# Head norms from one bank of sums, and value products and pieces woven into the projection loop

## What was changed

In a0, the squares are multiplied by `members` (128 x 32 for each of four steps), which puts the head sums of four steps into four bands of 32 rows of one PSUM bank; Ln and Exp work on 128 x 512 for four steps, two groups of four steps in a row, and a second small product (`carry`, by the transposed `members`, 32 rows deep) spreads the inverse roots over the 128 rows of each step, where `head` reads them from PSUM. The orders of TensorE, ScalarE and VectorE are rewritten: the cut of a step is spread over three turns of the loop, and steps 8 to 15 are brought two at a time during steps 0 to 3. In all three projections the values are made between the steps (`values_at`) instead of behind them (in a0 they were partly between), and the first fetch of the attention's operands stands after the ninth store (b1: the seventh).

```diff
...
-            hg, eps, blocks = ph.sb("hg", [P, 1]), ph.sb("eps", [P, 1]), ph.sb("blocks", [P, P])
-            sq, qn = ph.sb("sq", [P, 2 * nm, CH]), ph.sb("qn", [P, 2 * nm, CH])
-            pr = ph.psum("pr", [P, nm, CH])
+            hg, eps = ph.sb("hg", [P, 1]), ph.sb("eps", [P, 1])
+            members, spread = ph.sb("members", [P, 4, 32]), ph.sb("spread", [P, P])
+            sq, inv = ph.sb("sq", [P, 2 * nm, CH]), ph.sb("inv", [P, NCH, CH])
+            ps, pb = ph.psum("ps", [P, 2, CH]), ph.psum("pb", [P, 2, CH])
         vectors_in, first_set = ph.sem("vectors_in"), ph.sem("first_set")
         projected, biased, squared, summed, logged, inverted, headed, cast1, rest1, cast2, cut = (
             ph.sem(n) for n in ("projected", "biased", "squared", "summed", "logged", "inverted", "headed",
...
+        def values_at(n):
+            late = nm if rms else 0
+            return range(max(n - late, 0) * NT // (N - late), max(n + 1 - late, 0) * NT // (N - late))
         def free(eng, n):
...
-                fetch_at = (2 if rms else 3) * nm
+                fetch_at = 2 * nm + 1
...
-                    pool.memset(blocks[:, :], 1.0).then_inc(blocked, 1)
-                    view = blocks[:, :].rearrange("p (h e) -> p h e", e=dh)
+                    pool.memset(members[:, :, :], 1.0).then_inc(blocked, 1)
+                    view = members[:, :, :]
                     pool.wait_ge(blocked, 2)
                     pool.affine_select(out=view, in_=view, compare_op=ALU.is_ge, fill=0.0, base=0,
-                                       pattern=[[-dh, P // dh], [0, dh]], channel_multiplier=1).then_inc(blocked, 1)
+                                       pattern=[[0, 4], [-dh, 32]], channel_multiplier=1).then_inc(blocked, 1)
                     pool.wait_ge(blocked, 3)
                     pool.affine_select(out=view, in_=view, compare_op=ALU.is_ge, fill=0.0, base=dh - 1,
-                                       pattern=[[dh, P // dh], [0, dh]], channel_multiplier=-1).then_inc(blocked, 1)
+                                       pattern=[[0, 4], [dh, 32]], channel_multiplier=-1).then_inc(blocked, 1)
                     for n in range(N):
                         pool.wait_ge(biased, n + 1)
...
-                def sums(n):
+                def turn_members():
+                    pe.wait_ge(blocked, 4)
+                    pe.transpose(ps[:, 1, 0:P], members[:, :, :].rearrange("p m h -> p (m h)"), ident[:, :]).then_inc(turned, 1)
+                def sums(g):
+                    if g == 1:
+                        pe.wait_ge(spread_ok, 1)
+                    if g >= 2:
+                        pe.wait_ge(logged, g - 1)
+                    for m in range(nm):
+                        n = g * nm + m
+                        pe.wait_ge(squared, n + 1)
+                        pe.matmul(ps[32 * m:32 * m + 32, g % 2, :], members[:, m, :], sq[:, slot(n), :],
+                                  start=True, stop=True).then_inc(summed, 1)
+                def carry(n):
                     g, m = n // nm, n % nm
-                    if n == 0:
-                        pe.wait_ge(blocked, 4)
-                    if m == 0 and g:
-                        pe.wait_ge(logged, g)
-                    pe.wait_ge(squared, n + 1)
-                    pe.matmul(pr[:, m, :], blocks[:, :], sq[:, slot(n), :], start=True, stop=True).then_inc(summed, 1)
+                    pe.wait_ge(inverted, g + 1)
+                    if n >= 2:
+                        pe.wait_ge(headed, n - 1)
+                    rows = slice(32 * m, 32 * m + 32)
+                    pe.matmul(pb[:, n % 2, :], spread[rows, :], inv[rows, g, :], start=True, stop=True).then_inc(carried, 1)
                 def value(t):
...
                 if rms:
+                    turn_members()
                     group(project, 0)
-                    for g in range(1, NCH):
-                        group(project, g)
-                        group(sums, g - 1)
-                    for t in range(0, 4):
-                        value(t)
-                    group(sums, NCH - 1)
-                    for t in range(4, NT):
-                        value(t)
+                    group(project, 1)
+                    sums(0)
+                    sums(1)
+                    project(2 * nm)
+                    project(2 * nm + 1)
+                    for n in range(N):
+                        carry(n)
+                        if n < nm - 1:
+                            project(2 * nm + 2 * n + 2)
+                            project(2 * nm + 2 * n + 3)
+                        if n == nm:
+                            sums(2)
+                            sums(3)
+                        for t in values_at(n):
+                            value(t)
                 else:
-                    for g in range(NCH):
-                        group(project, g)
-                    for t in range(NT):
-                        value(t)
+                    for n in range(N):
+                        project(n)
+                        for t in values_at(n):
+                            value(t)
             @block.scalar
             def _(act):
...
-                    def roots(g):
-                        qs = slice(slot(g * nm), slot(g * nm) + nm)
-                        act.wait_ge(summed, (g + 1) * nm)
-                        if g >= 2:
-                            act.wait_ge(headed, (g - 1) * nm)
-                        if g == 0:
-                            act.wait_ge(blocked, 4)
-                        act.activation(qn[:, qs, :], pr[:, :, :], ACT.Ln, bias=eps[:, :], scale=1.0 / dh).then_inc(logged, 1)
-                        act.wait_ge(logged, g + 1)
-                        act.activation(qn[:, qs, :], qn[:, qs, :], ACT.Exp, scale=-0.5).then_inc(inverted, 1)
-                    def casts(n):
+                    def roots(first, last):
+                        for g in range(first, last + 1):
+                            act.wait_ge(summed, (g + 1) * nm)
+                            act.activation(inv[:, g, :], ps[:, g % 2, :], ACT.Ln, bias=eps[:, :],
+                                           scale=1.0 / dh).then_inc(logged, 1)
+                        for g in range(first, last + 1):
+                            act.wait_ge(logged, g + 1)
+                            act.activation(inv[:, g, :], inv[:, g, :], ACT.Exp, scale=-0.5).then_inc(inverted, 1)
+                    def first_cast(n):
                         act.wait_ge(headed, n + 1)
                         free(act, n)
                         act.activation(pieces[0][:, slot(n), :], qf[:, n, :], ACT.Copy).then_inc(cast1, 1)
-                        second(n)
+                    act.wait_ge(turned, 1)
+                    act.activation(spread[:, :], ps[:, 1, 0:P], ACT.Copy).then_inc(spread_ok, 1)
                     for n in range(2 * nm):
                         bring(n)
-                    for g in range(NCH):
-                        roots(g)
-                        for n in range(g * nm, (g + 1) * nm):
-                            if n + 2 * nm < N:
-                                bring(n + 2 * nm)
-                            casts(n)
+                    roots(0, 1)
+                    for n in range(N):
+                        first_cast(n)
+                        if n:
+                            second(n - 1)
+                        if n < nm:
+                            bring(2 * nm + 2 * n)
+                            bring(2 * nm + 2 * n + 1)
+                        if n == nm + 1:
+                            roots(2, 3)
+                    second(N - 1)
                 else:
                     for n in range(N):
...
                 def head(n):
-                    dve.wait_ge(inverted, n // nm + 1)
-                    dve.scalar_tensor_tensor(out=qf[:, n, :], in0=qf[:, n, :], scalar=hg[:, :], in1=qn[:, slot(n), :],
+                    dve.wait_ge(carried, n + 1)
+                    dve.scalar_tensor_tensor(out=qf[:, n, :], in0=qf[:, n, :], scalar=hg[:, :], in1=pb[:, n % 2, :],
                                              op0=ALU.mult, op1=ALU.mult).then_inc(headed, 1)
...
-                done = 0
-                for n in range(N):
-                    if rms:
+                if rms:
+                    for n in range(N):
                         head(n)
-                    if n and rms:
-                        third(n - 1)
-                    if rms and n >= (NCH - 2) * nm:
-                        for t in range(done, 2 * (n + 1 - (NCH - 2) * nm)):
+                        for t in values_at(n):
                             value(t)
-                        done = 2 * (n + 1 - (NCH - 2) * nm)
-                    rest(n)
-                    if n and not rms:
-                        third(n - 1)
-                third(N - 1)
-                for t in range(done, NT):
-                    value(t)
+                        if n >= 1:
```

(25 more changed lines are left out.)

## The computation

```python
def _rms(x, g):
    return x * jax.lax.rsqrt(jnp.mean(x * x, axis=-1, keepdims=True) + EPS) * g
q = (_rms(x, g_q) @ Wq + bq).reshape(B, T, H, d).transpose(0, 2, 1, 3)     # H = 16 heads of d = 16
kv = (_rms(x, g_kv) @ Wkv + bkv).reshape(B, T, 2, H, d)
scores = jnp.einsum('bhqd,bhkd->bhqk', _rms(q, g_head), _rms(k, g_head)) * scale
```

## The kernel as it stood

| what | value |
|---|---|
| median of 3 runs | 2575.46 us (2575.34 to 2579.39) |
| the profiled execution | 2577.39 us, span of its trace 2575.6 us |
| busy share of the span | PE 84%, DVE 66%, ACT 52%, POOL 15% |
| granted TensorE clock, first four of 40 slices (64.4 us each) | 7, 8, 5, 9 tenths |
| first output of the a0 projection's norms (`head`) / last third piece ends | 76.15 us / 146.56 us |
| a0: VectorE idle before the first `head` / before each of the three later groups of four | 22.92 us / 7.20 us |
| a0: first work of the attention phase on VectorE | 150.59 us |
| a1 projection: first matmul / first attention work on VectorE | 1263.58 us / 1312.30 us |
| b1 projection: first matmul / last value move starts | 1805.0 us / 1839.8 us |

### Profiler output for the unedited kernel

How to read it: one execution, slowest core, us unless ns; L and a number is a source line. 1 busy time by engine, 2 the same in 40 slices (tenths; PEclk the granted TensorE clock), 3 DMA queues, 4 the chain that set the end, 5 groups by cost and what they waited for, 6 DMA issues and landing times. The chain is left out here.

```text
span 2575.6 us, 40622 instructions
## 1 busy us (share of the span) xinstructions
PE 2164.4 (84%) x13236; PEld 1257.7 (49%) x13236; DVE 1698.3 (66%) x4632; ACT 1339.0 (52%) x2768; POOL 386.8 (15%) x420
## 2 busy tenths in 40 slices
PE   3679999986792987697479999797899999999797
PEld 2423333335691765587343334686533333333687
DVE  4489999926455544555578883656688888884655
ACT  2616777775462332454516666323266667767322
POOL 2220000014424100523220001400200000000300
PEclk7859999998895998899669999898789999999899
DMA  2335123003441001344273430100211100100100
GB/s 84 73 75 145 26 32 46 1 3 88 138 144 60 1 0 30 89 142 135 88 113 44 53 38 3 50 1 10 78 18 18 18 18 18 18 18 2 50 1 33
DMA packets 120616, 128.92 MB, mean 50 GB/s; under 512 B 30552, under 2 KB 99416, under 8 KB 120184
## 3 DMA queue, kind: packets, MB, share of 16 engines
q1 hardware_dynamic: 114280, 109.72, 19.4%
q0 software_dynamic: 6144, 16.79, 2.1%
HBM read 84.77 MB, written 46.14 MB: 51 GB/s over the span
## 5 line engine op out<-in xcount | busy, mean ns | idle before, releaser
L1044 ACT ACTIVATE a_at_PR<-a_at_s 128x512 f32<-128x512 f32 (+3 forms) x896 | 438.8, 555 | 210.5 <-PE a_at_s L956 159.6
L1069 DVE TENSOR_REDUCE a_at_mxp<-a_at_s 128x1 f32<-128x512 f32 x640 | 405.0, 683 | 42.3 <-PE a_at_s L941 40.7
L1044 ACT ACTIVATE b_at_PR<-b_at_s 128x512 f32<-128x512 f32 (+3 forms) x768 | 342.8, 490 | 145.2 <-PE b_at_s L960 99.4
L1066 DVE CUSTOM_DVE_ANT_0 b_at_junk<-b_at_s,b_at_mask 128x128 bf16<-128x128 f32 (+3 forms) x512 | 237.9, 486 | 49.4 <-PE b_at_s L941 35.3
L975 PE MATMUL a_at_o<-a_at_PR,a_at_VS 128*32 128x512 f32 (+3 forms) x1792 | 218.2, 559 | 0.1
L941 PE MATMUL a_at_s<-a_at_K,a_at_Q 99*128 99x512 bf16 (+1 forms) x560 | 203.5, 373 | 6.2 <-DVE a_at_mxp L1066 3.6
L1069 DVE TENSOR_REDUCE b_at_mxp<-b_at_s 128x1 f32<-128x512 f32 x256 | 176.0, 687 | 31.2 <-PE b_at_s L941 28.0
L956 PE MATMUL a_at_s<-a_at_Q,a_at_K 99*128 99x512 bf16 (+3 forms) x560 | 189.0, 358 | 5.3 <-ACT a_at_PR L1044 5.2
L975 PE MATMUL b_at_o<-b_at_PR,b_at_VS 128*32 128x512 f32 (+3 forms) x1536 | 163.6, 498 | 0.1
L941 PE MATMUL b_at_s<-b_at_K,b_at_Q 99*128 99x512 bf16 (+1 forms) x480 | 153.1, 339 | 9.7 <-DVE b_at_mxp L1066 6.2
L941 PE MATMUL a_at_s<-a_K,a_Q 99*128 99x512 bf16 (+1 forms) x336 | 137.0, 427 | 17.8 <-PEq L64 11.1
(11 more groups left out here) (362 smaller groups left out, 5067.6 us busy)
## 6 DMA issues: line engine op xcount, KB each, us to landing
m_xb<-xs SPq DMA_DIRECT2D x92, 128.0 KB, 2.2
ys<-m_ysb SPq DMA_DIRECT2D x92, 128.0 KB, 1.7
a_at_Q<-q SPq DMA_DIRECT2D x60, 128.0 KB
a_at_K<-k SPq DMA_DIRECT2D x60, 128.0 KB
q<-a_p_q SPq DMA_DIRECT2D x48, 128.0 KB, 1.8
k<-a_p_q SPq DMA_DIRECT2D x48, 128.0 KB, 1.8
xs<-in_moe_w SPq DMA_DIRECT2D x8, 720.0 KB
a_Q<-q SPq DMA_DIRECT2D x36, 128.0 KB
```

What stands on the lines that cost most here:

```text
L1044: act.activation(PR[:, n % 4, h, q0:CH], s2[:, bank2(q, n, h), q0:CH], ACT.Exp, scale=scale).then_inc(p_ready, 1)
L1066: dve.tensor_tensor_reduce(junk[:, bank, 0:cols], s1[:, bank, 0:cols], mask[:, CH - cols:CH], 1.0, NEG, ALU.add, ALU.max, to).then_inc(s1_ ...
L1069: dve.tensor_reduce(to, s1[:, bank, 0:cols], AX.X, ALU.max).then_inc(s1_free, 1)
```

## On the chip

New time over old: 1.0078, so slower.

The changed kernel takes 2595.49 us (2593.83 to 2599.15, 4 runs) against 2575.40 us: ratio 1.0078, 95% interval 1.0060 to 1.0095, so about 20 us slower. Its profiled execution took 2594.97 us, with a span of 2593.2 us, 17.6 us over the span before.

A forecast was written before the change was run, and what follows sets the result against it. ScalarE paced a1's steps before, TensorE would after; in a0 VectorE waited for the roots. Barriers close each phase, so gains reach the end: 5 (a1) + 4 (b1) + 1 (a0) = 10 us, 2565 us, range 2554 to 2577.

The forecast's parts named there:

- Less work on ScalarE for the roots: In a0, four of eight table loads and three quarters of each Ln and Exp go, some 5 + 12 us off ScalarE.
- The loop of steps 0 to 3: In a0, two projections between two spreads make a loop through three engines, estimated at 6.4 us, 9 at the lower clock.
- The case named as the strongest way to slower: TensorE stays at half clock through a0's loop: a0 loses 12 us, a1 and b1 gain only 6, 2581 us; slower 0.12.
- The first head: In a0, the first roots wait for eight sums instead of four, so the first head comes about 2 us later.
- The second half's eight sums in front of the spread of step 5: In a0, the second half's eight sums stand in front of step 5's spread; no size given.
- Sixteen spreads: In a0, sixteen spreading products join TensorE's work, each as dear as a sum, 1.05 us.
- two cases of the clock: a0 ends 10 us earlier at the full clock, as much later at the lower; 0 to 2 us of gain taken.
- a1 gains 5 us and b1 4: Values woven into the steps of a1 and b1 gain about 5 us and about 4 us.
- some 3 us: In a1, stores add some 3 us after sixteen steps that end near 1302.

## Looking back

### Why the prediction was wrong

The forecast was 2565 us, 10 us faster; the kernel became 20 us slower, at 2595.49 us (ratio 1.0078). Two steps of it failed, and by the phases of the traces each makes about 14 of the 30 us between the two. The projection with head norms (a0) was taken at a gain of 1 us and lost 13.4; the two others (a1 and b1) were taken at a gain of 9 us and lost 4.6.

**Main cause.** In steps 0 to 3 of a0 the change closes a ring through three engines: the spreading product on TensorE, the head on VectorE, the first cast and then two moves on ScalarE, two projections on TensorE, the next spread. It cost 7.7 to 9.3 us a step. With one order changed, the two moves ahead of the cast, a step took 4.0 us, TensorE stayed at its full clock in these steps, and the kernel came to 0.9992 of the time before. So this order alone is worth the whole loss: a0 then took 92.1 us instead of 110.0, 4.5 less than before the change, which pays for what a1 and b1 lose.

Point by point:

- *Less work on ScalarE for the roots (four table loads less, three quarters of each Ln and Exp gone):* right in the main. Eight steps' roots took 5.0 us, where four steps' had taken 6.5; Ln and Exp went from 15.5 to 4.9 us in all, a little over two thirds. With the moves ahead of the cast, spreads 128 rows deep and the constant rows moved, a0 took 79.7 us against 96.6, so the rewritten a0 as a whole, woven values included, was worth 17 us in its phase.
- *The loop of steps 0 to 3, estimated at 6.4 us a step at the full clock and 9 at the lower:* right in size. In one trace of the same a0 (of the run with a1 and b1 put back) a step took 6.8 us at a granted clock of 1.00, and in that of the changed kernel 7.7 to 9.3 us at 0.73. The step that failed is the next one: a0 was to end 10 us earlier at the full clock and as much later at the lower one, and the forecast took the middle, a gain of 0 to 2 us. But in that trace, with the full clock from head 1 to head 3, a0 still took 103.7 us, 7.1 more than before. From head 0 to head 3 it was 25.3 us in the changed kernel, 21.1 in that trace and 11.9 with the moves ahead of the cast: the waits of the ring cost more than the clock. The case named as the strongest way to slower, half clock in this loop and 12 us lost in a0, has nearly the size of the loss, but puts it down to the smaller part.
- *The first head, set 2 us later for four further sums:* mis-sized; it came 7.0 us later, 6.0 of them inside the phase. The four sums wait for squares that stand on GpSimd behind two fills of constant rows of 3.5 us each. Those fills had been there before, but the first roots did not wait for the squares behind them then. With the fills moved behind the last square, the first head came 7.0 us earlier and the kernel took 1.0033 of the time before, some 12 us less than changed.
- *The second half's eight sums in front of the spread of step 5:* named, but given no price. Head 5 came 7.8 us behind head 4, and 2.5 us behind it with the moves ahead of the cast.
- *Sixteen spreads, each as dear as a sum, 1.05 us:* so at the full clock; on average they took 1.5 us, 24.0 in all.
- *Steps 8 to 15:* the forecast had no term of their own for them beside its two cases of the clock. TensorE counted as busy for all of 30 us at a granted clock of 0.51 and set a pace of 4.0 us a step; from head 8 to head 15 that was still 3.2 us less than before. With the spreading product 128 rows deep instead of 32, the clock was 0.99, a step took 2.2 to 2.5 us, and the kernel 1.0022 of the time before, some 14 us less than changed.
- *a1 gains 5 us and b1 4:* wrong in sign. The weaving did end the compute of a1 earlier, by 6.0 us, near the 6.9 worked out (which, less 3 for the stores, would be a gain of 4 rather than 5). But the stores then end the phase: VectorE waited 11.27 us at the barrier instead of 3.42. The failed term is the "some 3 us" for the stores. The phases took 1.9 and 2.8 us longer, 1.4 of a1's because the value bias landed late, ahead of its first move. With the old order put back (values behind the steps, first fetch three stores later in a1 and two in b1) b1 took 36.2 us instead of 39.4. That the values behind the steps had covered the stores, or that the earlier fetch stands in front of more of them, is not told apart. For a1 the runs do not settle it, as it took 50.8 us with the old order and 50.7 us with the new.

What stays open is why the clock is held at its lower level. With narrow spreads (32 rows) it stayed there to the last of the steps in three traces and rose after 6 us in a fourth; with tall ones (128 rows) it rose soon in all three, and the mean clock of whole executions agrees (0.896 to 0.899 in the changed kernel, 0.902 to 0.907 with the tall spread alone). That the height matters is shown, how it acts is not.

### What to carry to other kernels

When an order is rewritten, follow each engine's queue around the loop: an instruction that waits for the loop itself (the cast) in front of one that feeds another engine (the move) closes a ring, and here that one place was worth 22 us. A reduction of work by waiting for more at once (eight sums instead of four) also pulls everything that stands in front of the extra inputs onto the path, here 7 us of fills on GpSimd. And work that ends a phase "alone" may be the cover for its stores: see what the phase would end on without it before counting it as gain.

### What the runs showed of the hardware that was not expected

A stretch in which TensorE counted as busy without a gap, 30.00 of 30.00 us, ran at a granted clock of 0.51; half of its time were products 32 rows deep. The same stream with these products 128 rows deep, most rows of the matrix zero, ran at 0.99, 0.93 and 0.91 in three traces.

The narrow product was also the dearer one. At the full clock, a spread and the six value products behind it took 1.96 us with 32 rows and 1.56 us with 128; the next weights began to load 1.05 us after the start of the narrow product and 0.43 us after that of the tall one. The count of busy time does not show this difference, and whether it is what holds the clock is not shown.

Gaps alone did not set the clock either: with the same gaps of 2.68 us behind the spreads of steps 1 and 2, the loop of steps 0 to 3 was granted 0.73 in the changed kernel and 1.00 over two steps in another trace of the same a0.
